# Attention's weighted sums in two halves, in the last eleven steps

## The edit

In steps whose first maximum lies past the last one (205 to 215), the burst is issued as two halves of four products: the first key tile's before the third score, the second key tile's before the sixth. Only the second half raises the semaphore. In all other steps, and after the last one, the burst stays whole.

```diff
-                def weigh(w):
+                def weigh(w, halves=(0, 1)):
 
                     gb, at = divmod(w, WPB)
                     pe.wait_ge(s["st_free"], no.st["score", w, 2 * CT - 1] + 1)
@@
-                    for h in range(2):
+                    for h in halves:
                         for i in range(CT):
                             last = nc.tensor.matmul(ps[32 * i:32 * i + 32, AV, 0:QC],
                                                     v_s[:, (gb * CT + i) // NQC % 2, 2 * at + h, :],
                                                     e[:, w % 2, h * CT + i, :],
                                                     start=(at == 0 and h == 0), stop=(at == WPB - 1 and h == 1),
                                                     tile_position=(0, 32 * i))
-                    last.then_inc(s["av_mm"], 1)
+                    if halves[-1]:
+                        last.then_inc(s["av_mm"], 1)
@@
                             if at == TURN_AT and gb:
                                 turn_sums(gb - 1)
-                            if w:
-                                weigh(w - 1)
+                        if w and max_of(w, 0) < ALL_MAXIMA and j == BURST:
+                            weigh(w - 1)
+                        if max_of(w, 0) >= ALL_MAXIMA and j in (BURST - 1, BURST + 2):
+                            weigh(w - 1, (j // BURST,))
                         score(w, j)
```

## What the kernel has to compute

```python
def _L3_conv_ref(x, Wq, Wk, Wv, Wo):
    ...
    q, k, v = (proj(Wq), proj(Wk), proj(Wv))
    scale = 1.0 / np.sqrt(HEAD_DIM).astype(np.float32)
    scores = jnp.einsum('bhqd,bhkd->bhqk', q, k) * scale
    attn = jax.nn.softmax(scores, axis=-1)
    out = jnp.einsum('bhqk,bhkd->bhqd', attn, v)
    out = out.transpose(0, 2, 1, 3).reshape(b, s, c)
    z = jnp.einsum('bsc,dc->bsd', out, Wo)
    return z.transpose(0, 2, 1).reshape(b, c, h, w)
...
x = x + _L3_conv_ref(_gn(x), L3_conv_Wq, L3_conv_Wk, L3_conv_Wv, L3_conv_Wo)
```

## Baseline

| | before |
|---|---|
| median of three runs | 2274.11 us |
| profiled execution, its own time | 2275.15 us |
| its span | 2273.3 us |
| TensorE busy, share of the span | 1771.8 us, 78% |
| VectorE busy | 1743.7 us, 77% |
| ScalarE busy | 1131.7 us, 50% |
| granted TensorE clock from 2150 us to the end | 1.00 |
| ScalarE's idle time before exponentials from 2215 to 2255 us, ended by scores | 8.8 us, 9 waits |

### Profiler output for the unedited kernel

The page is one execution under the profiler, slowest core; times in us unless marked ns, Lnnn a source line. Parts: engine busy times, 40 slices in busy tenths (PEclk is TensorE's granted clock), DMA queues, the critical chain, the costliest instruction groups (busy, mean ns, idle before and its releaser), DMA issues.

```text
span 2273.3 us, 36261 instructions
## 1 busy us (share of the span) xinstructions
PE 1771.8 (78%) x12204; PEld 1001.7 (44%) x12204; DVE 1743.7 (77%) x4324; ACT 1131.7 (50%) x2887; POOL 1161.6 (51%) x1282
## 2 busy tenths in 40 slices
PE   4344444468888876444489999999999999999998
PEld 2344444435454543344345555555534444444433
DVE  3777777769999984777488888878867888888871
ACT  2333333320000002333328888888777777777776
POOL 2777777726666663777577777777241000000000
PEclk9666666769999998766669999999999999999999
DMA  7877777710000009777443443443102111110101
GB/s 235 271 206 205 206 207 205 207 33 1 1 1 1 1 10 284 206 206 207 120 92 102 120 110 97 107 105 106 19 1 35 26 24 22 27 22 18 24 1 43
DMA packets 111257, 222.62 MB, mean 98 GB/s; under 512 B 18784, under 2 KB 63968, under 8 KB 110816
## 3 DMA queue, kind: packets, MB, share of 16 engines
q0 software_dynamic: 51840, 169.91, 25.7%
q1 hardware_dynamic: 59232, 50.40, 9.8%
HBM read 174.62 MB, written 24.38 MB: 88 GB/s over the span
## 4 chain that ended last, share of the span: by engine, by line
PE 43%; ACT 4%; issue 2%; DVE 2%; SPq 0%; DMA 0%; POOL 0%; ACTq 0%
PE ps L1328 13%; PE ps L1292 13%; PE ps L1306 11%; ACT l_e L1053 3%; PE ps L1385 2%; PE ps L1375 1%; PE ps L1313 1%; ACT corner L1027 1%; DVE l_mx L1174 1%; PE ps L1339 1%; PE ps L1345 0%; PE ps L1366 0%; PE ps L1352 0%; DVE l_rest L1162 0%; ACT l_part L1080 0%
## 5 line engine op out<-in xcount | busy, mean ns | idle before, releaser
L1174 DVE TENSOR_REDUCE l_mx<-ps 128x1 f32<-128x384 f32 x1728 | 835.0, 548 | 137.7 <-PE ps L1306 137.4
L1053 ACT ACTIVATE l_e<-ps 128x384 f32<-128x384 f32 x1728 | 724.3, 511 | 219.1 <-PE ps L1292 217.3
L1306 PE MATMUL ps<-l_ka,l_qs 96*128 96x384 bf16 x1728 | 571.7, 334 | 11.3 <-DMA l_qs<-l_part 6.1
L1292 PE MATMUL ps<-l_qs,l_ks 99*128 99x384 bf16 x1728 | 566.2, 331 | 10.3 <-ACT l_e L1053 4.5
L468 PE MATMUL ps<-c_ident,l_samp 128*128 128x128 f32 x486 | 116.8, 424 | 358.5 <-DVE l_samp L385 358.5
L225 POOL DMA_INDIRECT l_corner<-table,l_idx x324 | 314.8, 972 | 141.0 <-issue 97.9
L385 DVE SCALAR_TENSOR_TENSOR l_samp<-l_corner,l_wts,l_samp 128x128 f32<-128x128 f32 x972 | 285.3, 349 | 120.6 <-ACT l_samp L305 112.7
L1328 PE MATMUL ps<-l_e,l_v_s 128*32 128x384 f32 x3456 | 332.4, 493 | 1.6 <-ACT l_e L1053 0.8
L614 DVE SCALAR_TENSOR_TENSOR l_prod<-ps,c_b,l_pad 128x384 f32<-128x384 f32 x588 | 312.3, 608 | 25.1 <-PE ps L649 25.1
L1292 PEld LDWEIGHTS ps<-l_qs,l_ks 99*128 99x128 bf16 x1728 | 166.5, 97 | 368.9 <-ACT l_e L1053 194.7
L550 POOL TENSOR_TENSOR l_prod<-l_prod 128x1152 f32<-128x1152 f32 x84 | 221.3, 2635 | 141.0 <-DVE l_prod L614 141.0
(11 more groups left out here) (158 smaller groups left out, 1919.4 us busy)
## 6 DMA issues: line engine op xcount, KB each, us to landing
table<-l_tok SPq DMA_DIRECT2D x32, 640.0 KB, 7.6
l_ka<-l_part SPq DMA_DIRECT2D x96, 72.0 KB
l_ks<-l_part SPq DMA_DIRECT2D x96, 72.0 KB, 2.7
l_corner<-table,l_idx POOLq DMA_INDIRECT x324, 3.7
l_qs<-l_part SPq DMA_DIRECT2D x96, 48.0 KB
corner<-table,idx POOLq DMA_INDIRECT x270, 3.7
x_map<-in_x SPq DMA_DIRECT2D x2, 1152.0 KB, 6.5
l_qs<-l_part SPq DMA_DIRECT2D x96, 24.0 KB
```

The costliest lines, as they stand in the source:

```text
L1053: nc.scalar.activation(e[:, w % 2, i, :], ps[:, st_bank(at), 0:QC], ACT.Exp).then_inc(s["st_free"], 1)
L1174: nc.vector.tensor_reduce(mx[:, ga % MAX_SLOTS, u // NQC, u % NQC:u % NQC + 1], ps[:, ab_bank(at), 0:CH], AX.X, ALU.max) \
L1292: nc.tensor.matmul(ps[:, bank, 0:QC], ks[:, head % 2, kt * 128:(kt + 1) * 128], qs[:, gb % 3, j * QC:(j + 1) * QC], start=True, stop=True) \
L1306: nc.tensor.matmul(ps[:, bank, 0:CH], qs[0:KROWS, ga // CT % 3, q0:q0 + 128], ka[:, head % 2, k0:k0 + CH], start=True, stop=True).then_inc ...
```

## Measured

About level: a run takes 0.27% less time than it did.

The kernel with the change takes 2269.06 us (median of 11 runs, 2266.35 to 2270.77), the kernel before, beside it, 2274.68 us (median of 11). The ratio is 0.9973, 95% interval 0.9965 to 0.9981: about 6.1 us faster by the ratio (the two medians themselves differ by 5.6). The forecast was 2265.5 us, range 2263 to 2269, and 8.7 us saved, so the median lies at the upper edge, and the saving is some two and a half microseconds short. The profiled execution took 2269.17 us at a span of 2267.3 us.

What follows compares the result with a forecast made beforehand. No engine was taken as full: ScalarE and TensorE take turns, ScalarE running dry behind each burst. Savings of 6.65 (seven steps), 0.7 (step 207) and 1.35 us (three plain) made about 8.7, giving 2265.5 us, range 2263 to 2269.

Steps and rivals of the forecast that it cites:

- ScalarE's dry spell is what costs, and the split shortens it: Steps 205 to 215: the 1.43 us burst leaves ScalarE idle 0.96 to 0.98 us per step; halves of 0.72 us shorten this.
- In a plain step the first gap is about 0.45 us: Step without a turned chunk: third score comes about 0.45 us late behind the first half; step saves about 0.45 us.
- The second half costs under 0.1 us: Plain step: three filled banks, 1.15 us of exponentials against 1.09, cover the second half, which costs under 0.1 us.
- In a step with a turned chunk TensorE becomes the limit: The chunk's copy nearly closes ScalarE's gap; TensorE's weighing 1.43, scores 1.32, product and turning 0.97 make 3.72 us.
- Such a step takes about 3.9 us and saves 0.95: Step with a turned chunk: 3.72 us of TensorE work plus short waits, about 3.9; seven such steps save 6.65 us.
- Three plain steps save 1.35 us, step 207 another 0.7: Outside the seven steps with a turned chunk: three plain steps save 1.35 us, step 207, without a product before it, 0.7.
- Slower, if each half pays its own start and ScalarE stops 0.6 us twice: Stops of 1.2 against 0.97 us per step; eleven steps lose about 2.6 us, 2276.7 us; chance of slower 0.02.

## Review

### Why the prediction was right in direction and too large in size

The main cause of the gain: eight matrix products of weighted sums, issued in one piece, held TensorE for 1.43 us, while only three banks of scores lay ahead of ScalarE; it ran dry in each step, for 0.96 us in most. In two halves of about 0.78 us, with scores between them, ScalarE waits 0.18 and 0.22 us in a step in which a chunk of finished sums is turned too, and the step takes 4.11 us instead of 4.88. Over the stretch of the eleven steps, from step 204's exponentials to the last burst, the traces show 6.30 us saved; the runs show 2269.06 against 2274.68 us, ratio 0.9973 (0.9965 to 0.9981).

That the split is the larger part was shown by each part alone. With the halves one score later, the first where the whole burst had been, the stretch was 4.55 us shorter than before and the kernel took 2271.35 us (ratio 0.9985, 0.9975 to 0.9994); with the whole burst one score earlier the stretch was 0.91 us shorter, and its total time could not be told apart (ratio 0.9998, 0.9988 to 1.0008). Both together save 6.30: the early half fills the time in which TensorE waits for ScalarE's copy of the turned chunk before it may enter the next bank, and such a step falls from 4.47 to 4.11 us.

Point by point:

- "ScalarE's dry spell is what costs, and the split shortens it": right. Its idle time ahead of the exponentials fell by 5.9 us, the profiled span by 6.0.
- "In a plain step the first gap is about 0.45 us": right, 0.45 and 0.44 us, but not by the terms that were written. A half of 0.72 us and 0.37 to the next full bank, less two exponentials of 0.38, make 0.33. The half took 0.78 us and started 0.08 us after the end of the exponential that it waits for, which accounts for about the rest.
- "The second half costs under 0.1 us": wrong, it left a hole of 0.23 us. So a plain step takes 3.84 us and saves 0.31, not 0.45.
- "In a step with a turned chunk TensorE becomes the limit": right. In the chain of waits such a step is TensorE from end to end, and with the exponentials cut to half their width it took 4.05 us instead of 4.11. Only in the one step where ScalarE also copies a batch's sums did less work for ScalarE help more (4.41 to 4.06).
- "Such a step takes about 3.9 us and saves 0.95": too much; it takes 4.11 us, and the seven intervals that were put at 6.65 us together saved 5.10. This is the term that was mis-sized. TensorE's work was summed to 3.72 us with the weighing at 1.43, as if two halves cost what the whole did, and 0.2 us was allowed for waits. Two halves cost 0.79 + 0.78 = 1.57 us, 0.14 more. And each starts late: three scores and the gap to the second half take 0.59 us, while three scores ahead of the next product take 0.50; two scores and the gap to the first half take 0.47 us, where two scores by themselves are 0.33. That is 0.14 + 0.09 + 0.14 = 0.37 us of the 0.39 by which 4.11 exceeds 3.72. In a plain step the same costs make the hole: three scores, the gap and the second half take 1.38 us (2210.28 to 2211.66) against 1.15 us for three exponentials.
- "Three plain steps save 1.35 us, step 207 another 0.7": too much; outside the seven intervals the stretch saved 1.20 us of the 2.05. Steps 205 and 206 together saved 0.33 us up to the next copy of a turned chunk, where 0.9 was forecast. Step 205 gained 0.53 us (4.15 to 3.62, fourth score's exponential to the next step's fourth), since the hole behind its second half falls into the next interval. Step 206 gained nothing (4.47 us in both) and lost 0.20 us behind its second half. It also carries the products that bring in the row maxima, whose result ScalarE copies (0.47 us). Before, that copy lay in the gap that the whole burst made, and the step took 0.32 us more than a plain one; with the change these products stand behind the first half, their copy fills no gap, and the step takes 0.63 us more (4.47 against 3.84). With both halves one score later, so that these products stand ahead of the first half, the same step took 4.06 us. The prediction did not look at this row work.
- "Slower, if each half pays its own start and ScalarE stops 0.6 us twice": the extra start is real, but the stops were 0.18 and 0.22 us in a step with a turned chunk, 0.45 and 0.23 in a plain one.

Why a half is not half: cut by chunk instead of by key tile, the four products of a half lie on two of the array's four strips of 32 columns, two in a row on each, and take 1.42 us, as long as the whole burst of eight on four strips. Cut by key tile, each strip has one product, and the half takes 0.78 us. So a second product in a row adds about 0.65 us (1.43 - 0.78), and some 0.13 us (0.78 - 0.65) is paid once per burst or half: an estimate from these two durations. The Trainium skill, "TensorEngine Tiling (Array Packing)", section "Key Properties", says that tiles operate independently and that a change of tiling mode drains TensorE. The first the trace bears out (1.42 us for half the products on half the strips); for the second no run here separates a drain from the other costs of the 0.09 to 0.14 us at a half's start.

### What to carry to other kernels

When a producer with a shallow ring of buffers has a long side job, cut the job so that each piece, with the refilling of the ring ahead of it, takes no longer than the consumer needs to empty the ring (here 1.38 us against 1.15 still left a hole of 0.23), and put the pieces where the producer would wait anyway. Add up the producer's work again afterwards with each piece's own start and end, since it may be the next limit: here two halves cost 0.14 us more than the whole, and a later start each. Products that run side by side on strips of the array are better cut along their sequence than across the strips (0.78 us a half against 1.42).

### What had not been expected of the hardware

Half of the products of a burst took as long as all of them (1.42 against 1.43 us) when they lay on half of the strips; the forecast for that run had been 1.3 us. The step then took 5.37 us, 1.26 more than with the halves by key tile.
